# Seven small tiles allocated ahead of the large ones in the first and the last phase of a fused kernel

## The edit

In `front` the seven tiles `fstats`, `fmv`, `frstd`, `fshift`, `fpower`, `feps`, `fminus` (48, 16, 8, 8, 4, 4 and 4 float32 elements per partition) are allocated ahead of `xn` instead of behind `idst`. In `back` the five large tiles `b_z`, `b_yb`, `b_zh`, `b_zl`, `b_res` are allocated behind the seven tiles of norm statistics (6, 2, 2, 2, 1, 1 and 1 elements per partition) instead of ahead of them. Nothing else is altered.

```diff
--- before.py
+++ after.py
@@ -507,6 +507,13 @@
             s1h, s1l, wvh, wvl, wgh, wgl = (fc[k] for k in ("s1h", "s1l", "wvh", "wvl", "wgh", "wgl"))
             ident, bvr, bgr = fc["ident"], fc["bvr"], fc["bgr"]
             xg, x_in = (fc["xg0"], sb("xg1", [P, SUB, C])), fc["x_in"]
+            stats = sb("fstats", [P, 2, SUB, 6])
+            mv = sb("fmv", [P, 2, SUB, 2])
+            rstd = sb("frstd", [P, 2, SUB])
+            shift = sb("fshift", [P, 2, SUB])
+            power = sb("fpower", [P, SUB])
+            eps = sb("feps", [P, SUB])
+            minus = sb("fminus", [P, SUB])
             xn = sb("xn", [P, 2, C])
             nth = sb("nth", [P, 2, CT, P], F32R)
             ntl = sb("ntl", [P, 2, CT, P], F32R)
@@ -521,13 +528,6 @@
             adb_sum = sb("adb_sum", [P, C])
             wgt = sb("wgt", [P, NIDS])
             idst = sb("idst", [1, NIDS], I32)
-            stats = sb("fstats", [P, 2, SUB, 6])
-            mv = sb("fmv", [P, 2, SUB, 2])
-            rstd = sb("frstd", [P, 2, SUB])
-            shift = sb("fshift", [P, 2, SUB])
-            power = sb("fpower", [P, SUB])
-            eps = sb("feps", [P, SUB])
-            minus = sb("fminus", [P, SUB])
             psT = [ps("psT0"), ps("psT1")]
             psV = ps("psV")
             psG = ps("psG")
@@ -1079,11 +1079,6 @@
             oh = sb("b_oh", [P, 2, C], F32R)
             ol = sb("b_ol", [P, 2, C], F32R)
             y = sb("b_y", [P, 2, C])
-            z = sb("b_z", [P, 2, C])
-            yb = sb("b_yb", [P, D, C])
-            zh = sb("b_zh", [P, 2, C], F32R)
-            zl = sb("b_zl", [P, 2, C], F32R)
-            res = sb("b_res", [P, D, C])
             stats = sb("b_stats", [P, 6])
             mv = sb("b_mv", [P, 2])
             rstd = sb("b_rstd", [P, 2])
@@ -1091,6 +1086,11 @@
             power = sb("b_power", [P, 1])
             eps = sb("b_eps", [P, 1])
             minus = sb("b_minus", [P, 1])
+            z = sb("b_z", [P, 2, C])
+            yb = sb("b_yb", [P, D, C])
+            zh = sb("b_zh", [P, 2, C], F32R)
+            zl = sb("b_zl", [P, 2, C], F32R)
+            res = sb("b_res", [P, D, C])
             psC = [ps("b_psC0"), ps("b_psC1")]
             psP = ps("b_psP")
             psO = [ps("b_psO0"), ps("b_psO1")]
```

## The program it belongs to

```python
# x: (8, 2048, 512) float32
def _hyena_fwd(x, ...):
    proj = (x @ in_proj_w + in_proj_b).reshape(B, L, C, ORDER + 1)
    v = proj[..., 0]
    x_branches = [proj[..., i] for i in range(1, ORDER + 1)]
    vc = v.transpose(0, 2, 1)
    vc = lax.conv_general_dilated(vc, short_w, window_strides=(1,), padding=((1, 1),), feature_group_count=C, ...)
    v = (vc + short_b[None, :, None]).transpose(0, 2, 1)
...
    for i in range(ORDER):
        h_fft = jnp.fft.rfft(coefs[:, :, i], n=n, axis=0)
        conv = jnp.fft.irfft(v_fft * h_fft[None], n=n, axis=1)[:, :L, :]
        output = x_branches[i] * conv
    return output @ out_w + out_b

def _L0_ffn_ref(x, W, b, ids, weights):
    out = jnp.einsum('k,kod,bsd->bso', weights, W[ids], x)
    return out + jnp.einsum('k,ko->o', weights, b[ids])

x = x + _L0_attn_ref(_layernorm(x), ...)
x = x + _L0_ffn_ref(_layernorm(x), ...)
```

## Baseline

| | |
|---|---|
| time, median of 3 runs | 2469.04 us (2466.74 to 2471.54) |
| profiled execution: its time, its span | 2469.04 us, 2467.2 us |
| granted TensorE clock, mean over the span | 0.981 of full speed |
| TensorE busy | 2342.2 us (95%) |
| VectorE busy | 1555.0 us (63%) |
| ScalarE busy | 845.4 us (34%) |
| GpSimd busy | 913.5 us (37%) |
| DMA | 496.59 MB, mean 201 GB/s |

### Profiler output for the unedited kernel

One profiled execution on the slowest core, in us unless ns is written; L12 is line 12 of the kernel. 1 busy time (PEld: TensorE's weight loads), 2 busy tenths in 40 slices (PEclk: granted clock), 3 DMA queues, 4 the chain that ended last, 5 costly groups with the idle time before them and its releaser, 6 DMA issues. The chain is left out here.

```text
span 2467.2 us, 39561 instructions
## 1 busy us (share of the span) xinstructions
PE 2342.2 (95%) x12804; PEld 1580.8 (64%) x12804; DVE 1555.0 (63%) x2188; ACT 845.4 (34%) x1151; POOL 913.5 (37%) x1189
## 2 busy tenths in 40 slices
PE   7689999999999999779999978999999999999998
PEld 2267777877787777433333326777777777777776
DVE  5834444344444434357767757888888888888886
ACT  3334444444444444234444442222222222222222
POOL 1322222222222222000000006666666666666664
PEclk9889999999999999889999989999999999999999
DMA  5534544544454554689999987655555555555553
GB/s 181 213 98 155 199 138 165 184 177 157 140 195 145 174 169 181 253 310 339 347 333 340 346 298 246 215 171 174 175 173 173 175 173 170 170 174 175 173 176 99
DMA packets 207925, 496.59 MB, mean 201 GB/s; under 512 B 18411, under 2 KB 18732, under 8 KB 190836
## 3 DMA queue, kind: packets, MB, share of 16 engines
q1 hardware_dynamic: 153588, 395.09, 49.8%
q10 hardware_dynamic: 54272, 100.68, 11.1%
HBM read 276.27 MB, written 219.43 MB: 201 GB/s over the span
## 5 line engine op out<-in xcount | busy, mean ns | idle before, releaser
L1052 DVE TENSOR_TENSOR m_m<-m_psA,m_spec 128x1024 f32<-128x1024 f32 x256 | 295.4, 1216 | 149.6 <-PE m_psA L957 146.1
L1212 ACT ACTIVATE b_z<-b_y,b_shift,b_rstd 128x512 f32<-128x512 f32 x128 | 104.5, 816 | 713.3 <-POOL b_shift L1179 703.4
L707 POOL TENSOR_TENSOR vl<-v,vh 128x512 fp32r<-128x512 f32 x128 | 165.2, 1290 | 390.1 <-ACT vh L661 390.1
L974 PE MATMUL m_psW<-m_m,mats 64*64 64x512 f32 x2048 | 248.7, 592 | 0.0
L957 PE MATMUL m_psA<-m_xin,mats 64*64 64x512 f32 x1536 | 203.5, 605 | 43.4 <-DMA m_xin<-spec 36.4
L180 PE MATMUL b_psF<-wfh,b_zh 128*128 128x512 f32 x512 | 214.6, 419 | 3.5 <-DVE b_zl L1315 3.5
L180 PE MATMUL psV<-wvh,nth 128*128 128x512 f32 x512 | 213.6, 417 | 0.6 <-DVE ntl L789 0.6
L180 PE MATMUL b_psO<-woh,b_oh 128*128 128x512 f32 x512 | 211.1, 412 | 0.0
L808 DVE TENSOR_TENSOR gto<-psG,bgr 128x512 f32<-128x512 f32 x128 | 87.7, 685 | 195.3 <-PE psG L182 195.1
L181 PE MATMUL psV<-wvl,nth 128*128 128x512 f32 x512 | 201.0, 393 | 0.0
L182 PE MATMUL b_psF<-wfh,b_zl 128*128 128x512 f32 x512 | 200.9, 392 | 0.0
(11 more groups left out here) (122 smaller groups left out, 4537.5 us busy)
## 6 DMA issues: line engine op xcount, KB each, us to landing
m_xin<-spec SPq DMA_DIRECT2D x31, 2304.0 KB, 14.7
spec<-fs1o SPq DMA_DIRECT2D x32, 2048.0 KB, 10.6
spec<-m_wo ACTq DMA_DIRECT2D x64, 1024.0 KB, 9.8
b_fin<-spec SPq DMA_DIRECT2D x128, 512.0 KB, 3.9
xg<-in_L_attn_x_dram SPq DMA_DIRECT2D x64, 512.0 KB, 6.2
gate_d<-gto SPq DMA_DIRECT2D x32, 1024.0 KB, 3.9
b_gin<-gate_d SPq DMA_DIRECT2D x128, 256.0 KB, 4.1
b_xin<-in_L_attn_x_dram SPq DMA_DIRECT2D x256, 128.0 KB, 3.5
```

Of the source, the lines that this page charges most:

```text
L707: pool.tensor_tensor(vl[:, t % 2], v[:, t % 2], vh[:, t % 2].bitcast(F32), ALU.subtract).then_inc(v_lo, 1)
L974: mm = pe.matmul(psW[pair % 2][half[slot], q, :], ws[slot][half[q]], m[half[q], pair % RM, part, slot, :], start=part == 0, stop=part == 1)
L1052: dve.tensor_tensor(m[:, (k - 2) % RM, part], psA[k % RA][:], spec[:, par, part], ALU.mult).then_inc(m_done, 1)
L1212: act.activation(z[:, t % 2], y[:, t % 2], ACT.Identity, bias=shift[:, t % 2:t % 2 + 1], scale=rstd[:, t % 2:t % 2 + 1]).then_inc(z_done, 1)
```

## Timing with the edit

Change in run time: +1.0%.

The changed kernel takes 2492.93 us (2491.86 to 2500.28, 6 runs) against 2469.09 us before (2466.74 to 2471.54, 6 runs): a ratio of 1.0103, 95% interval 1.0090 to 1.0116. It is 24 us slower. The profiled execution has a span of 2493.6 us against 2467.2.

A forecast was written before the change was run, and what follows sets the result against it. The prediction took TensorE to set the end of both changed phases and hidden loads and other engines to add nothing: 2469 us plus 0 gives 2469.0 us, range 2463.0 to 2477.0.

The forecast's parts named there:

- That TensorE sets the end of both phases: In the touched stretches TensorE is busy 825.2 of 840.0 us in the first phase and 920.0 of 920.0 in the last.
- That only read and write speed could change: Both phases: no instruction, wait or transfer added or removed; large tiles start 368 and 60 bytes higher, or somewhat more.
- That moved loaded operands cost nothing because their loads run under the matmuls: Both phases: nth, ntl, xn, zh, zl, z are the stationary side, with loads hidden under the matmuls; no time added.
- The sum's only exposed matmuls: First phase: the matmuls whose streamed operand moves, those of vh and vl, 53.5, 47.1 and 47.4 us of the stretch.
- The sum of 0 us: Whole kernel: the change adds nothing to 2469 us.
- The priced rival: A start address slows TensorE's reads: 3% on vh and vl matmuls, 4.4 us; 1% on all in both stretches, 17 us.
- Slower by over 0.2%: Whole kernel: outcome given a chance of 0.14, against 0.78 for within 0.2% and 0.08 for faster.
- That slower engines or stores would hide: Last phase: additions of 683 or 1282 ns may take 5% longer and end before TensorE asks; slower stores hide too.

## Afterwards

### Why the prediction was wrong

The main cause: the change moved the tiles that TensorE loads (nth, ntl, b_zh, b_zl) relative to the weights that it streams against them, by 416 and 224 bytes, neither a multiple of 256. At such a distance a stream of 128-column loads and 512-column fp32r matmuls runs at about 233 ns a matmul instead of 227. That gives 137 ns on each of 128 tiles of the first phase (17.5 us) and 37 ns on each of 126 tiles of the last (4.7 us), together 22.2 us of the 26.4 us between the two profiled spans; the medians of six runs differ by 23.8 us. Most of the rest went with the clock: 2.7 us in the preparation and 1.5 us in one adapter tile. With a pad that makes the two shifts 512 and 256 bytes, everything else of the change left in, the kernel took 2470.5 us against 2469.28 before (ratio 1.0000, 0.9985 to 1.0015).

- **That TensorE sets the end of both phases** was right, and is why the loss shows in full. TensorE was busy 920.0 of 920 us in the last phase before and after.
- **That only read and write speed could change** was right. The instructions are the same on every engine. The distances were taken as 368 and 60 bytes or somewhat more; each small tile takes up a multiple of 32 bytes, so they were 416 and 224.
- **That moved loaded operands cost nothing because their loads run under the matmuls** is the step that failed. It looked at the duration of a load, which indeed did not change (188 ns before and after), and took overlap for independence. A load of 0.19 us and a matmul of 0.39 us start together at 609.31 us in the timeline, and the step between matmuls depended on how the two operands are placed: 227 or 233 ns. The sum's only exposed matmuls were those of vh and vl, which went from 443, 389 and 391 ns to 443, 392 and 394: 3 ns on 256 matmuls of each of two kinds, 1.5 us at most.
- **The sum of 0 us** came from that step. The priced rival, 1% on all matmuls of both phases for 2486 us, was near in kind, since it named a start address that slows TensorE's own reads, and low in size: the first phase grew by 18.5 us of 874.5 (2.1%), the last by 6.1 of 990.6 (0.6%), since in the last only one of two projections had its operand moved. Slower by over 0.2% was given a chance of 0.14, too little: the profile had no row at any other placement. The large tiles of both phases all stood at the same place modulo 256 bytes, so its even 227 ns steps said nothing about others.
- **That slower engines or stores would hide** was not put to the test by the change: additions on VectorE and GpSimd lasted 684 and 1280 ns after, 683 and 1282 before.
- **Not the clock, in the main.** From 200 to 1000 us and from 1520 to 2440 us the granted clock was 1.00 before and after, and there the steps of 233 ns stand. The clock goes with smaller parts of the profiled difference: over the first 138 us it was 0.87 before and 0.82 after, and the preparation took 2.7 us more; near the end, after a wait of about 2 us, one adapter tile ran mostly at the lower clock and took 1.5 us more.
- **Not alignment as such.** With the streamed weights alone 32 bytes off, and every loaded tile moved by a multiple of 128, the kernel took 2499.24 us. With nth and ntl moved by 288 bytes, which is 32 modulo 256, the v product, whose weights were moved by 32, took 2816 ns a tile (2813 before) and the gate product, whose weights were moved by 256, 2799 (2722 before).

The Trainium skill, "SBUF — State Buffer", section "SBUF: two separate sides", says of the engine side that "PE, ACT, and DVE's dedicated pair never wait on anyone" (PE is TensorE). That is about one engine holding up another, and the trace agrees in so far as the adapter product kept its pace (3177 ns a tile, 3172 before) when only the tiles that the other engines write and read beside it were moved off. What these runs add concerns TensorE's own two operands: 227 or 233 ns a matmul by the distance between their addresses. The Trainium skill, "TensorE: Matmul & The Clock Gate", section "Back-to-back issue gap", says that the spacing of matmuls in such a stream is set by the load and the matmul together; the trace agrees in so far as the step changed with the place of the loaded operand against the streamed one, while a load lasted 188 ns before and after.

What stays open: why the distance matters. That the two reads meet in the memory would fit, but no run shows it. The period of 256 bytes rests on shifts of 256 and 512 being free and seven other residues being slow, of which 192 only by 2 ns; that both operands may stand 32 bytes higher together rests on the v and the output product of one kernel. The output product's sum moved between 2633 and 2674 ns with its own distance at 0. The phase's first tiles, in some executions at the lower clock for longer, raise the mean by 6 to 28 ns; without the first eight the range is 2624 to 2647 ns, with steps that settle later in the slower kernels, and why is not known.

### What to carry to other kernels

Where TensorE is the limit and every matmul loads new weights, compare the starts of successive matmuls in the timeline at several placements, and don't trust an even step as the best or as a property of the shape. In this kernel the fast placement was a multiple of 256 bytes between the fp32r tiles that are loaded and those that are streamed against them, with the small tiles behind the large ones or padded to such a size; in another it is the first one to try. A change that only reorders allocations can be a change of timing wherever it shifts one operand of a matmul against the other.

### What the runs showed of the hardware that was not expected

- The step of 128-column load and 512-column fp32r matmul in the gate product was 226.7 ns at distance 0 modulo 256 bytes and 233.0 to 234.2 ns at 32 to 160; at 192 it was 228.8. In the adapter product it was 233.7 at 224.
- The slow steps are a fixed pattern, not noise: 232, 238, 230 after the change, 236 and 231 in turn with the loaded tiles 64 bytes up. In the kernel before, a tile of the adapter product starts with uneven steps (231, 231, 235, 229, 232, 231, behind two long ones) and then settles at 227; the output product, with its tiles at distance 64, never settles.
- Transposes of fp32 tiles kept a median step of 108 to 109 ns at every placement.
- The clock accounts for single slow tiles: at a granted clock of 0.50, at the start of the last phase, the same matmuls started 427 ns apart and not 227.
